# A decoder layer on one core: LayerNorm moments in one interleaved pass, one softmax division per pair, new orders

### What is the reference?

```python
def _layernorm(x, eps=1e-05):
    m = mean(x, axis=-1); v = var(x, axis=-1)
    return (x - m) / sqrt(v + eps)
# attention: 16 query heads, 4 key/value heads of 16 channels, RMS-normed, rotated, causal softmax
x = _layernorm(x + attention(x) @ Wo.T + bo)
# a decayed recurrence over the 128 rows, keys x, values ctx: y = numerator / denominator
x = _layernorm(x + wkv(time_decay, time_first, x, ctx))
# feed-forward with sign weights, 1024 hidden channels
x = _layernorm(x + relu(x @ sign(up).T * up_scale) @ sign(down).T * down_scale * output_scale)
```

### What was edited?

Three things in the arithmetic. `moments` reads the two sequences interleaved, element by element, in one `bn_stats` of 512 elements; its two halves of the result (even and odd elements) are the two sequences' count, mean and sum of squared deviations, and the `bn_aggr` steps, their semaphores and the `mv` tensors go. `attend_norm` divides both sequences at once from two PSUM banks side by side, and leaves the heads in the order they come in, with the rows of the output weights reordered to match. And all engines' lists, the PSUM banks and the engine of some steps are set anew, among them a VectorE form of `scale_heads` for pair 5.

```diff
-        stats = [sb(f"stats{n}", [128, MV_N, T, 6]) for n in range(3)]
-        mv = [sb(f"mv{n}", [128, MV_N, T, 2]) for n in range(3)]
+        stats = [sb(f"stats{n}", [128, MV_N, T, 3]) for n in range(3)]
...
         ON = dict(
-            hi_done="GGGGAAAA",
-            stack_done="AVAAAVVA",
-            kv_done="VGGGGGGG",
-            newt_done="GGVGGGVG",
-            guess_done="GGGGGGGV",
-            r3_done="GGGGVVVV")
+            qn_done="GGGGGVGG",
+            hi_done="GGGAAAGA",
+            stack_done="AAAAAVVA",
+            kv_done="VGGVGVGG",
+            newt_done="GVVGGGGV",
+            guess_done="VVGGVVVG",
+            lo2_done="GGGVGGVG",
+            r3_done="GGGVVVGV")
...
-        PV = ((4, 5), (0, 1), (6, 7), (6, 6), (7, 6), (6, 1), (2, 3), (1, 1))
+        PV = ((4, 5), (6, 7), (0, 1), (2, 3), (4, 5), (0, 1), (6, 7), (4, 5))
...
# inverse_root, on GpSimd
-                nc.gpsimd.tensor_scalar(veps[n][:, p % MV_N], mv[n][:, p % MV_N, :, 1], LN_EPS, 1.0, ALU.add, ALU.mult)\
+                nc.gpsimd.tensor_scalar(veps[n][:, p % MV_N], stats[n][:, p % MV_N, :, 2], 1.0 / D, LN_EPS, ALU.mult, ALU.add)\
...
-            def attend_norm(p, t):
-
-                done(dve, "un_tr", p, t + 1)
-                o = banks[:, PV[p][t]].rearrange("p (j g d) -> p j g d", j=REP, g=KVH)
-                nc.vector.reciprocal(prec[:, t].rearrange("p (j g) -> p j g", j=REP), o[:, :, :, HD])\
+            def attend_norm(p):
+
+                done(dve, "un_tr", p)
+                o = banks[:, PV[p][0]:PV[p][0] + T].rearrange("p t (j g d) -> p (t j) g d", j=REP, g=KVH)
+                nc.vector.reciprocal(prec[:].rearrange("p t (j g) -> p (t j) g", j=REP), o[:, :, :, HD])\
                     .then_inc(sems["prec_done"], 1)
-                done(dve, "prec_done", p, t + 1)
-                nc.vector.tensor_tensor(att[:, p % ATT_N, t].rearrange("p (g j) d -> p j g d", g=KVH), o[:, :, :, 0:HD],
-                                        prec[:, t].rearrange("p (j g) -> p j g", j=REP).unsqueeze(3)
-                                        .to_broadcast([128, REP, KVH, HD]), ALU.mult).then_inc(sems["att_done"], 1)
+                done(dve, "prec_done", p)
+                nc.vector.tensor_tensor(att[:, p % ATT_N].rearrange("p t (j g) d -> p (t j) g d", j=REP), o[:, :, :, 0:HD],
+                                        prec[:].rearrange("p t (j g) -> p (t j) g", j=REP).unsqueeze(3)
+                                        .to_broadcast([128, T * REP, KVH, HD]), ALU.mult).then_inc(sems["att_done"], 1)
...
# moments, on VectorE
-                for t in range(T):
-                    nc.vector.bn_stats(stats[n][:, p % MV_N, t], rows_of[:, t, :]).then_inc(sems[f"bn{n + 1}"], 1)
-                for t in range(T):
-                    done(dve, f"bn{n + 1}", p, t + 1)
-                    alone(dve)
-                    nc.vector.bn_aggr(mv[n][:, p % MV_N, t], stats[n][:, p % MV_N, t]).then_inc(sems[f"ag{n + 1}"], 1)
+                nc.vector.bn_stats(stats[n][:, p % MV_N].rearrange("p t k -> p (t k)"), rows_of.rearrange("p t d -> p d t"))\
+                    .then_inc(sems[f"ag{n + 1}"], 1)
...
-        "wo": chunked(a(L0_attn_Wo).T),
+        "wo": chunked(a(L0_attn_Wo).T.reshape(H, HD, D)[order].reshape(D, D)),
```

The end of VectorE's list, as one piece of the new orders:

```diff
             done(dve, "out_done", 4)
             scale_out(6)
-            add_out(6)
             low_bits(7, 3)
             moments(2, 6)
-            landed(dve, "stored", 3)
-            normed(2, 5)
             scale_out(7)
             done(dve, "out_done", 5)
             add_out(7)
+            moments(2, 7)
             landed(dve, "stored", 4)
             normed(2, 6)
-            moments(2, 7)
             landed(dve, "stored", 5)
             normed(2, 7)
```

More of the change, by code:

```diff
@@ new lines, in build @@
+        PJ = (0, 2, 4, 0, 6, 0, 4, 6)
+        SC = (((2, 6), (2, 4)), ((0, 2), (6, 2)), ((4, 2), (0, 2)), ((6, 2), (2, 0)),
+              ((4, 0), (4, 0)), ((6, 0), (0, 6)), ((4, 0), (4, 6)), ((6, 4), (0, 6)))
+        PV = ((4, 5), (6, 7), (0, 1), (2, 3), (4, 5), (0, 1), (6, 7), (4, 5))
+        AC = (4, 6, 4, 2, 5, 2, 3, 6)
+        WO = (4, 6, 5, 2, 7, 2, 3, 1)
+        X1 = (7, 3, 6, 0, 1, 3, 1, 1)
+        YT = (4, 4, 0, 1, 3, 3, 1, 3)
+        X2 = (3, 3, 1, 2, 3, 2, 5, 1)
+        DN = (3, 0, 0, 6, 7, 2, 4, 3)
@@ L358, in _ @@
             head_rows(1)
-            done(sp, "qkv_mm", 3)
+            load_x(2)
+            head_rows(2)
             load_xT(7)
+            head_rows(3)
+            load_x(3)
+            head_rows(4)
             load_ctx(1)
[L362 to L366, removed]
             load_ctx(2)
-            done(sp, "r1_done", 1)
+            head_rows(5)
             load_x(4)
@@ L622, in from_scores @@
                 products(0, 1)
-                attention_to_tokens(0, 0)
                 done(pe, "probs_done", 1, 1)
                 project(5)
+                attention_to_tokens(0, 0)
                 attention_to_tokens(0, 1)
+                done(pe, "rot_done", 4)
+                done(pe, "probs_done", 1, 2)
+                scores(1, 1, guarded)
+                attention_to_channels(0)
+                done(pe, "probs_done", 1, 3)
                 products(1, 0)
-                attention_to_channels(0)
-                done(pe, "rot_done", 4)
-                scores(1, 1, guarded)
                 project_out(0)
-                attention_to_tokens(1, 0)
-                done(pe, "probs_done", 1)
+                products(1, 1)
+                done(pe, "r1_done", 0)
                 if guarded:
@@ L636, in from_scores @@
                 scores(2, 0, guarded)
-                done(pe, "r1_done", 0)
-                products(1, 1)
+                attention_to_tokens(1, 0)
+                attention_to_tokens(1, 1)
                 done(pe, "probs_done", 2, 1)
                 project(6)
-                attention_to_tokens(1, 1)
-                done(pe, "att_done", 1, 1)
+                attention_to_channels(1)
                 x1_to_channels(0)
-                products(2, 0)
-                attention_to_channels(1)
-                done(pe, "ek_done", 0)
                 done(pe, "rot_done", 5)
+                done(pe, "probs_done", 2, 2)
                 scores(2, 1, guarded)
                 project_out(1)
-                done(pe, "probs_done", 2)
+                done(pe, "probs_done", 2, 3)
+                products(2, 0)
+                products(2, 1)
+                done(pe, "r1_done", 1)
                 if guarded:
@@ L654, in from_scores @@
                 attention_to_tokens(2, 0)
-                done(pe, "r1_done", 1)
-                products(2, 1)
+                attention_to_tokens(2, 1)
                 done(pe, "probs_done", 3, 1)
                 project(7)
-                attention_to_tokens(2, 1)
-                done(pe, "att_done", 2, 1)
-                products(3, 0)
[L662 to L666, removed]
+                done(pe, "rot_done", 6)
+                attention_to_channels(2)
+                done(pe, "probs_done", 3, 2)
+                scores(3, 1, guarded)
+                project_out(2)
+                done(pe, "probs_done", 3, 3)
+                products(3, 0)
+                done(pe, "r1_done", 2)
                 done(pe, "probs_done", 3)
@@ L689, in from_scores @@
                 scores(5, 0, guarded)
+                done(pe, "ek_done", 1)
+                x2_to_channels(0)
+                products(4, 1)
+                done(pe, "probs_done", 5, 1)
+                x1_to_channels(2)
+                attention_to_tokens(4, 0)
+                attention_to_tokens(4, 1)
+                ffn_up(0, 0)
                 done(pe, "r1_done", 3)
-                products(4, 1)
+                ffn_up(0, 1)
+                done(pe, "probs_done", 5, 2)
+                done(pe, "ek_done", 2)
+                scores(5, 1, guarded)
                 done(pe, "att_done", 4, 1)
[L693 to L699, removed]
-                attention_to_channels(4)
-                done(pe, "probs_done", 5, 2)
-                ffn_up(0, 1)
-                project_out(4)
[L704 to L713, removed]
+                ffn_up(0, 2)
+                attention_to_channels(4)
+                done(pe, "probs_done", 5, 3)
+                products(5, 0)
+                products(5, 1)
+                ffn_up(0, 3)
+                attention_to_tokens(5, 0)
+                ffn_down(0, 0)
+                attention_to_tokens(5, 1)
+                project_out(4)
                 done(pe, "hid_done", 0, 6)
                 mixed_to_tokens(1)
-                attention_to_tokens(5, 1)
                 ffn_down(0, 1)
+                attention_to_channels(5)
                 done(pe, "z_done", 1)
@@ L742, in from_scores @@
                 scores(7, 0, guarded)
-                done(pe, "probs_done", 6)
+                x1_to_channels(4)
                 ffn_up(1, 0)
-                ffn_up(1, 1)
```

(196 more changed lines are left out.)

417 lines of the change are left out of this document (194 added, 223 removed).

### What does the profiler show before the change?

How to read it: one execution, slowest core, us unless ns; L and a number is a source line. 1 busy time by engine, 2 the same in 40 slices (tenths; PEclk the granted TensorE clock), 3 DMA queues, 4 the chain that set the end, 5 groups by cost and what they waited for, 6 DMA issues and landing times.

```text
span 182.9 us, 3983 instructions
## 1 busy us (share of the span) xinstructions
PE 159.1 (87%) x1388; PEld 108.4 (59%) x1388; DVE 164.4 (90%) x376; ACT 135.4 (74%) x269; POOL 98.8 (54%) x121
## 2 busy tenths in 40 slices
PE   7979579999999988899798999998976799999930
PEld 2445334564654646476576568757756687788820
DVE  1499997869999899999999999999999999999991
ACT  3625596999688886999868999585689788599700
POOL 8235750685235557227669447862968265734421
PEclk9999969999999999999999999999999999999995
DMA  5899454040950061500502300002100001011113
GB/s 173 245 351 399 169 80 126 0 91 0 182 163 4 0 147 26 119 4 0 123 26 100 133 0 2 0 4 66 51 0 4 0 0 61 0 57 61 61 61 118
DMA packets 17990, 14.66 MB, mean 80 GB/s; under 512 B 12656, under 2 KB 13616, under 8 KB 17712
## 3 DMA queue, kind: packets, MB, share of 16 engines
q1 hardware_dynamic: 17424, 13.87, 26.4%
q10 hardware_dynamic: 544, 0.50, 0.8%
HBM read 9.52 MB, written 2.10 MB: 64 GB/s over the span
## 4 chain that ended last, share of the span: by engine, by line
DVE 41%; PE 30%; issue 11%; ACT 9%; POOL 4%; DMA 3%; DVEq 1%; ACTq 1%; POOLq 0%
PE banks L408 5%; DVE ratio L1696 5%; DVE state L1686 4%; PE banks L567 4%; DVE hid_lo L1744 4%; PE banks L524 4%; PE banks L463 3%; PE banks L583 3%; DMA gain_in<-gains_dram 3%; DVE stats L1657 3%; PE banks L491 3%; DVE x L1675 2%; ACT probs L953 2%; DVE rope_b L1599 2%; DVE mv L1661 2%
## 5 line engine op out<-in xcount | busy, mean ns | idle before, releaser
L953 ACT ACTIVATE probs<-banks 128x1024 f32<-128x1024 f32 x32 | 31.8, 1028 | 6.4 <-PE banks L470 6.3
L567 PE MATMUL banks<-x2hi,up_sb 128*128 128x256 f16 x128 | 29.0, 273 | 1.8 <-DVE x2lo L1737 1.6
L583 PE MATMUL banks<-dn_sb,hid_hi 128*128 128x256 bf16 x128 | 29.1, 273 | 0.3 <-DVE hid_lo L1744 0.3
L583 PE MATMUL banks<-dn_sb,hid_lo 128*128 128x256 bf16 x128 | 29.1, 273 | 0.0
L567 PE MATMUL banks<-x2lo,up_sb 128*128 128x256 f16 x128 | 29.0, 273 | 0.0
L408 PE MATMUL banks<-wqkv_sb,xT_sb 128*128 128x384 f32 x64 | 24.8, 535 | 0.2 <-ACT probs L953 0.2
L1001 ACT ACTIVATE banks<-banks,ups_man 128x256 f32<-128x256 f32 x48 | 19.6, 453 | 4.6 <-PE banks L567 4.4
L1335 POOL TENSOR_TENSOR qn<-rot,rscale 128x640 f32<-128x640 f32 x8 | 10.6, 1330 | 18.5 <-DVE rscale L1584 10.6
L408 PEld LDWEIGHTS banks<-wqkv_sb,xT_sb 128*128 128x128 f32 x64 | 13.2, 212 | 10.3 <-issue 2.8
L1328 POOL TENSOR_TENSOR rstd<-veps,half_neg 128x2 f32<-128x2 f32 x24 | 18.0, 755 | 1.3
L1686 DVE TENSOR_TENSOR_SCAN state<-dec_sb,ke 128x1032 f32<-128x1032 f32 x8 | 18.5, 2306 | 0.1
(11 more groups left out here) (123 smaller groups left out, 379.7 us busy)
## 6 DMA issues: line engine op xcount, KB each, us to landing
x_sb<-x_dram SPq DMA_DIRECT2D x8, 256.0 KB, 3.6
ctxT_sb<-ctxT_dram SPq DMA_DIRECT2D x8, 256.0 KB, 3.1
out_dram<-outb SPq DMA_DIRECT2D x8, 256.0 KB, 2.2
xT_sb<-xT_dram SPq DMA_DIRECT2D x7, 256.0 KB, 4.9
up_f<-up_dram SPq DMA_DIRECT2D x1, 1024.0 KB, 7.1
dn_f<-down_dram SPq DMA_DIRECT2D x1, 1024.0 KB, 9.1
wqkv_sb<-wqkv_dram ACTq DMA_DIRECT2D x2, 192.0 KB, 3.2
xT_sb<-xT_dram SPq DMA_DIRECT2D x2, 128.0 KB, 2.9
```

The source lines that it names most:

```text
L567: mm = nc.tensor.matmul(banks[:, UP[p][n], s * T * S:(s + 1) * T * S], up_sb[:, c, j * 128:(j + 1) * 128], part[:, c, :, :].rearrange("p t ...
L583: mm = nc.tensor.matmul(banks[:, DN[p], t * D:(t + 1) * D], part[:, j, t * S:(t + 1) * S], dn_sb[:, j, :], start=(j == 0 and t == 0 and m ...
L953: nc.scalar.activation(probs[:, (T * p + t) % PROBS_N, 2 * h:2 * h + 2].rearrange("p n j s -> p n (j s)"), banks[:, b:b + 2], ACT.Exp).the ...
```

### What were the times without the change?

| what | value |
|---|---|
| time, median of 3 runs | 185.66 us (183.31 to 185.95) |
| profiled execution: its own time, its span | 184.64 us, 182.9 us |
| VectorE (DVE) busy | 164.4 us, 90% of the span, 376 instructions |
| TensorE (PE) busy | 159.1 us, 87% |
| ScalarE (ACT) busy | 135.4 us, 74% |
| GpSimd (POOL) busy | 98.8 us, 54%, 121 instructions |
| chain that ended last, by engine | DVE 41%, PE 30%, issue 11%, ACT 9%, POOL 4% |

### What happened to the run time?

The edit saved 2.2% of the run time.

The changed kernel takes 180.48 us (median of 10 runs, 180.06 to 182.37); the kernel before takes 185.39 us beside it (10 runs, 183.31 to 187.27). The ratio is 0.978, 95% interval 0.973 to 0.983: about 2.2% faster, 4.9 us by the medians. The profiled execution took 181.23 us, with a span of 179.4 us.

What follows compares the result with a forecast made beforehand. TensorE was taken as the limit in the first third, VectorE later. VectorE's net 8 us, less 3 where TensorE is full, less 1 of waits, plus 1, gave 5 us below 185.66: 180.6 us, range 176.5 to 185.0.

Steps and rivals of the forecast that it cites:

- The price of one interleaved pass: In the moments: one pass over 512 elements costs 0.69 us if the interleaved read runs at full rate.
- The way to the other side: Interleaved read takes two cycles per element, a moment about 1.2 us, kernel about 190 us; slower by over 2%: 0.10.
- The moments' saving: On VectorE: 24 moments, each from 1.17 us to 0.69 us, save 0.48 us each, 11.5 us in all.
- The division's saving: On VectorE: each pair's division goes from 1.34 us to about 0.94 us, 3.2 us less over eight pairs.
- VectorE's net work: About 14.7 us off VectorE, near 6.5 us put on it from GpSimd: it loses about 8 us net.
- work taken over from GpSimd: Put on VectorE: about nine 512-element operations at 0.69 us, one key swap less counted in, near 6.5 us.
- How much reaches the end: Of VectorE's 8 us, about 3 are lost where TensorE is full and about 1 to small new waits.
- GpSimd's slower halves of the division leaving the chain: In the chain: these halves leave it, which with the tail's last moments gives about 1 us together.
- The tail: At the kernel's end: the last moments lose 0.48 us, part of about 1 us gained with GpSimd's halves.

### Why was the prediction right in its time and wrong in its sum?

The forecast was 180.6 us, made of 8 us less work on VectorE, of which 3 would be lost where TensorE is full and 1 to new waits, and 1 gained in the chain and the tail. The measured time is 180.48 us. That it came so close is luck: two steps missed in opposite directions.

**The main cause, as measured.** The 4.9 us come from VectorE's shorter steps, less what the new lists and engine choices cost it. Four kernels with the new lists, banks and engine choices show it. With two-pass moments and a division for each sequence the kernel took 194.7 us, with VectorE busy for 174.0 us; with the joint division but two-pass moments 192.8 us, busy 171.8; with one-pass moments but a division for each sequence 183.0 us, busy 164.1; with both shorter steps 180.5 us, busy 161.6. VectorE's idle time in the profiled executions of these four is 16.9 to 18.2 us, so the time follows its busy time nearly one for one. The kernel before took 185.1 to 185.5 us, with VectorE busy for 164.4 and idle for 18.5. The new lists and engine choices put 9.6 us on VectorE and the two shorter steps take 12.4 off: 2.8 us less busy time is what is left.

The parts are not a sum. Under the old lists one-pass moments alone gave 1.4 us (183.7 us, ratio 0.995), as VectorE's idle time rose to 21.3 us; putting the two-pass moments back into the changed kernel costs 12.3 us. Between kernels that both have one-pass moments, the new lists and engine choices are worth 0.7 us (183.7 and 183.0 us), which the intervals of their ratios, 0.991 to 0.999 and 0.981 to 0.995, do not tell from nothing. The joint division brings 2.5 us more (180.5 us, 0.973 to 0.983); the four executions without it, 182.38 to 183.45 us, all lie above the ten with it, 180.06 to 182.37 us.

**The price of one interleaved pass: right.** One `bn_stats` over two interleaved sequences was put at 0.69 us if the read runs at full rate, and takes 0.694. The way to the other side, a moment of 1.2 us from a read at half rate and 190 us in all, did not happen.

**The moments' saving: mis-sized.** It was worked out as 24 times 0.48 us, 11.5 us, from mean durations. By busy time it is 9.7 us (26.2 less 16.5 us by the groups, the instructions of one line and shape), since 412 ns is the duration of one instruction and neighbours overlap. 48 instructions with a mean of 412 to 414 ns were busy for 17.9 us, not 19.8.

**The division's saving: mis-sized in the same direction.** 3.2 us forecast, 2.4 us by the groups (10.7 less 8.3): the reciprocal with 32 sums took 346 ns and not the 0.25 us assumed. In time the joint division was worth 2.5 us.

**VectorE's net work: this step failed.** The forecast was that VectorE would lose about 8 us net; it lost 2.8. Missing are 1.8 us in the moments and 0.8 in the division, and other steps grew by 0.5 us together. Then there is the overlap: the groups alone fell by 5.4 us, and 80 instructions fewer also overlap less, which gives 2.6 back. The 6.5 us for work taken over from GpSimd (nine steps at 0.69 us, which make 6.2) was near: numerator halves 2.9, low halves 1.4, key products 1.3, heads 0.8 and denominators 0.6 sum to 7.0 us, and the key swaps fell by 0.8.

**How much reaches the end: this step failed too.** Three of eight microseconds were to be lost where TensorE is full, and one to new waits. Instead the 2.8 us less busy time and 0.7 us less idle time both show in the span, 3.5 us. TensorE is no longer full from 30 to 60 us (27.37 of 30) and does 59.2 us of work from 60 to 120 us, where it did 55.6. Under the old lists a part of the saving was lost, as the forecast had it: with one-pass moments alone, VectorE was busy 5.2 us less, the profiled span was 2.4 us shorter and the median 1.4 us, and TensorE was as full from 30 to 60 us as before (29.64 of 30).

**GpSimd's slower halves of the division leaving the chain: right in direction, and not the whole of it.** GpSimd's share of the chain fell from 4% to 2%. With six steps of the recurrence (key products and halves of the division) given back to GpSimd, the changed kernel took 187.5 us. VectorE's idle time rose by 4.8 us, 3.2 us of it in waits for GpSimd's inverse roots, and GpSimd's share of the chain to 9%: that is the lateness that was forecast. Beside it, 4.1 us of work left VectorE and its busy time rose by 1.9 us, as some VectorE steps stand still while GpSimd runs a step over 512 elements, which the forecast did not have. It is not a rule by itself: with one-pass moments under the old lists, moving seven such steps to VectorE costs 2.3 us.

**The tail: right.** About 0.5 us less was forecast for the last moments; from the last scaling to the end it went from 4.95 to 4.25 us.

What stays open. Of the 12.3 us that two-pass moments cost in the changed kernel, the trace shows 9.6 us of moments and 4 us of other VectorE steps that became longer, ahead of the overlap; why those became longer no run here separates. No run has the joint division under the old lists and banks, so it isn't shown that it needs the new ones. And TensorE's granted clock differed a little, in the mean of an execution 0.970 to 0.996 of full speed in the changed kernel and 0.962 to 0.990 in the kernel before, whose fastest execution (182.07 us) had the highest; how much of the 4.9 us goes with it is not separated.

### What carries over to other kernels?

Where several engines run fixed lists, take the parts of a change apart in both directions: a part can be worth 1.4 us in the old lists and 12.3 in the new ones, and neither number is its value alone. Work out savings from busy time and not from mean duration times count, and take off the overlap that vanishes with the instructions. Before moving a step from a full VectorE to an idle GpSimd, look at which VectorE steps would run beside it: here those that read two operands from SBUF, or copy within it, took 0.7 to 1.2 us longer each beside GpSimd steps of 1.3 to 1.6 us.

### What did the runs show of the hardware?

Some VectorE steps stall until a GpSimd step ends. With six steps of the recurrence given back to GpSimd, two copies of 128 elements took 2.47 us beside GpSimd's instead of 0.28, and two steps of `ratio`, which read `ke` and `state` from SBUF, took 3.33 us instead of 1.42. It works the other way too: in the changed kernel a key product on GpSimd took 2.99 us and ended 0.88 us after a scan on VectorE that had begun 0.2 us ahead of it. Another, begun 0.83 us after a scan, took 2.35 us and also ended 0.88 us after it; the shortest took 1.09.

```profile
97.96 2.99 POOL L1353 TENSOR_TENSOR ke<-ke,ctxT_sb 128x512 f32<-128x512 f32 x1 [0.89 <-ACT ke L968]
```

```profile
97.76 2.31 DVE L1675 TENSOR_TENSOR_SCAN state<-dec_sb,ke 128x1032 f32<-128x1032 f32 x1
```

Steps of another form did not stall. In the changed kernel GpSimd was busy from 84.97 to 87.90 us with two steps that read SBUF, and beside them VectorE's `hid_lo`, `att` and `z`, each with an operand in PSUM, took 0.69 us each; the one-pass moments of 88.31 us, with one operand in SBUF, took 0.69 us beside a GpSimd step that had begun at 88.24.

The Trainium skill, page "SBUF — State Buffer", section "Who interferes with whom", says that a VectorE instruction with two SBUF inputs contends with a GpSimd instruction that reads SBUF, that a copy in a mode that uses both VectorE ports does so too, and that the shared ports are an exclusive lock, so that the one that comes second waits. For `ratio` and the scan the trace agrees, in both directions; no run here shows in which mode the copies ran. The fp32 interleaved read at 694 ns for 512 elements, against 676 for a plain one, was the other thing worth knowing: two sequences' moments cost one instruction where, as here, their elements lie a fixed stride apart.
